# Token weight rows written in four copies and spread by transfers, expert 1's transposes dropped

**Profiler page.** How to read it: one execution, slowest core, us unless ns; L and a number is a source line. 1 busy time by engine, 2 the same in 40 slices (tenths; PEclk the granted TensorE clock), 3 DMA queues, 4 the chain that set the end, 5 groups by cost and what they waited for, 6 DMA issues and landing times.

```text
span 199.0 us, 3339 instructions
## 1 busy us (share of the span) xinstructions
PE 194.6 (98%) x1194; PEld 161.0 (81%) x1194; DVE 133.8 (67%) x297; ACT 92.6 (47%) x194; POOL 1.7 (1%) x11
## 2 busy tenths in 40 slices
PE   8999999999999999999999999999999999999993
PEld 7846846546556759999999999999999999999993
DVE  0577352346548687696878867887877878878743
ACT  2315546306306675494545534535436345364440
POOL 3000000000000000000000000000000000000000
PEclk9999999999999999999999999999999999999998
DMA  6999999999999999601888692069189860000003
GB/s 230 380 415 409 403 406 407 408 407 410 404 409 415 407 414 416 263 0 7 27 237 134 173 185 12 3 246 112 8 282 77 27 27 0 0 3 0 0 3 92
DMA packets 11312, 41.09 MB, mean 206 GB/s; under 512 B 1376, under 2 KB 2592, under 8 KB 11296
## 3 DMA queue, kind: packets, MB, share of 16 engines
q1 hardware_dynamic: 11168, 40.76, 66.1%
q10 hardware_dynamic: 128, 0.11, 0.2%
HBM read 39.03 MB, written 0.46 MB: 198 GB/s over the span
## 4 chain that ended last, share of the span: by engine, by line
PE 86%; DMA 8%; SPq 3%; DVE 1%; issue 0%; POOL 0%; POOLq 0%
PE scores L946 30%; PE ptb L984 18%; PE ob L946 8%; DMA rows<-ctx_n 8%; PE scores L1082 8%; PE ob L1059 6%; SPq L298 2%; PE tail L854 2%; PE ptb L846 2%; PE mb L864 1%; PE mb L1045 1%; PE ob L911 1%; PE ptb L875 1%; DVE rows L839 1%; PE mb L911 1%; PE ob L901 1%
## 5 line engine op out<-in xcount | busy, mean ns | idle before, releaser
L490 ACT CAST hhi<-rows 128x448 fp32r<-128x448 f32 (+1 forms) x33 | 18.3, 555 | 49.9 <-DVE rows L771 48.0
L776 DVE TENSOR_TENSOR hlo<-rows,hhi 128x448 fp32r<-128x448 f32 (+1 forms) x33 | 20.1, 611 | 16.5 <-ACT hhi L490 16.2
L946 PE MATMUL scores<-x2hi,whi 128*128 128x448 f32 (+1 forms) x114 | 29.6, 341 | 0.0
L946 PE MATMUL scores<-x2hi,wlo 128*128 128x448 f32 (+1 forms) x114 | 29.3, 338 | 0.0
L946 PE MATMUL scores<-x2lo,whi 128*128 128x448 f32 (+1 forms) x114 | 29.2, 337 | 0.0
L662 DVE TENSOR_TENSOR wlo<-ring,whi 128x768 fp32r<-128x768 f32 x28 | 26.8, 958 | 2.2
L403 ACT CAST whi<-ring 128x768 fp32r<-128x768 f32 x28 | 23.2, 830 | 0.0
L1059 PE MATMUL ob<-rows,probsT 125*56 125x256 f32 x192 | 22.0, 381 | 0.2 <-DMA rows<-ctx_n 0.2
L984 PE MATMUL ptb<-hhi,whi 128*128 128x448 f32 x60 | 21.8, 363 | 0.0
L984 PE MATMUL ptb<-hhi,wlo 128*128 128x448 f32 x60 | 21.7, 362 | 0.0
L984 PE MATMUL ptb<-hlo,whi 128*128 128x448 f32 x60 | 21.6, 360 | 0.0
(11 more groups left out here) (207 smaller groups left out, 256.6 us busy)
## 6 DMA issues: line engine op xcount, KB each, us to landing
rows<-ctx_n SPq DMA_DIRECT2D x24, 512.0 KB, 12.7
ring<-ctx_t SPq DMA_DIRECT2D x24, 500.0 KB, 8.2
ring<-wffn SPq DMA_DIRECT2D x14, 768.0 KB, 12.5
rows<-w32T SPq DMA_DIRECT2D x6, 224.0 KB, 11.2
front<-xw SPq DMA_DIRECT2D x1, 768.0 KB, 4.4
first<-wffn SPq DMA_DIRECT2D x1, 768.0 KB, 15.6
first<-wffn SPq DMA_DIRECT2D x2, 384.0 KB, 15.7
wkv<-wproj SPq DMA_DIRECT2D x1, 512.0 KB, 10.3
```

The source lines that it names most:

```text
L490: act.copy(hhi[u % 2][:, t], hid[u % 2][:, t]).then_inc(hhi_done, 1)
L776: dve.tensor_tensor(hlo[u % 2][:, t], hid[u % 2][:, t], hhi[u % 2][:, t].bitcast(F32), ALU.subtract).then_inc(hlo_done, 1)
L946: ins = mm(dst, w[k], xx[:, k, t], start=n == 0, stop=n == 3 * KD - 1)
```

**Starting point.**

| what | value |
|---|---|
| time, median of 3 runs | 200.88 us (200.83 to 200.96) |
| profiled execution: its time, its span | 200.79 us, 199.0 us |
| TensorE matmul busy, of the span | 194.6 us (98%) |
| VectorE busy | 133.8 us (67%) |
| ScalarE busy | 92.6 us (47%) |
| share of TensorE in the chain that ended last | 86% |
| granted TensorE clock, mean | 0.997 |
| row transfers `rows<-w32T` | 6 of 224.0 KB, median 11.2 us from issue to landing |

**Reference program.**

```python
probs = jax.nn.softmax(x @ router_w.T, axis=-1)
w = _top_p_weights(probs, TOP_P)
for e in range(n_exp):
    g = jax.nn.silu(x @ gate_w[e].T)
    u = x @ up_w[e].T
    y = g * u @ down_w[e].T
    out = out + y * w[:, e:e + 1]
```

**Change tried.** The router's product `rw8` is written with each token's eight weights four times side by side, so the transpose into `ptb[1]` and the copy into `w32T` have 32 partitions, `i * 8 + e` holding copy i of expert e. The row of an expert is now spread by four transfers, each reading another copy and writing 32 of the 128 partitions. Expert 1 gets its row in this way too, ahead of expert 2; its four transposes and its ScalarE copy go.

```diff
+COPIES = 4
-        w32T_bank = ptb[1][0:E, 0:TOK]
+        w32T_bank = ptb[1][0:COPIES * E, 0:TOK]
-        w32T = sb("w32T", [E, TOK])
+        w32T = sb("w32T", [COPIES * E, TOK])
-        rw8 = sb("rw8", [P, PAIRS, E])
+        rw8 = sb("rw8", [P, PAIRS, COPIES, E])
-        wb_in = [sem(f"wb_in{e}") for e in range(2, E)]
+        wb_in = [sem(f"wb_in{e}") for e in range(1, E)]
             def load_weight_rows(e):
-                one = w32T[e:e + 1, :].rearrange("r (a t) -> r a t", a=1).broadcast_to([1, P, TOK])
-                sp.dma_start(wbs[e], one).then_inc(wb_in[e - 2], 16)
+                m = P // COPIES
+                for i in range(COPIES):
+                    one = w32T[i * E + e:i * E + e + 1, :].rearrange("r (a t) -> r a t", a=1).broadcast_to([1, m, TOK])
+                    sp.dma_start(wbs[e][i * m:(i + 1) * m, :], one).then_inc(wb_in[e - 1], 16)
...
             sp.wait_ge(w32T_ready, 1)
+            load_weight_rows(1)
             for e in range(2, E):
                 load_weight_rows(e)
...
             router_rows_to_sbuf()
             silu(9)
-            weights_to_sbuf(1)
             hidden_hi(0)
...
-                dve.tensor_tensor(rw8[0:PT, lo:hi, :], keep[0:PT, 0:n, :], pn[0:PT, 0:n, :], ALU.mult).then_inc(rw8_ready, 1)
+                kept, share = [w[0:PT, 0:n, :].rearrange("p n (a e) -> p n a e", a=1).broadcast_to([PT, n, COPIES, E])
+                               for w in (keep, pn)]
+                dve.tensor_tensor(rw8[0:PT, lo:hi, :, :], kept, share, ALU.mult).then_inc(rw8_ready, 1)
...
                 if u % IC == 0:
-                    dve.wait_ge(*((wb_in[e - 2], 16) if e >= 2 else (wb_ready, e + 1)))
+                    dve.wait_ge(*((wb_in[e - 1], COPIES * 16) if e >= 1 else (wb_ready, 1)))
...
-                    transpose(w32T_bank[:, n * PT:(n + 1) * PT], rw8[0:PT, n, :], w32T_ps if n == PAIRS - 1 else None)
+                    transpose(w32T_bank[:, n * PT:(n + 1) * PT], rw8[0:PT, n, :, :].rearrange("p a e -> p (a e)"), w32T_ps if n == PAIRS - 1 else None)
...
             weight_rows(0)
             router_rows()
-            weight_rows(1)
             up(9)
```

More of the change, by code:

```diff
@@ L1016, in weight_rows @@
                 for n in range(PAIRS):
-                    transpose(wb_ps[e][:, n * PT:(n + 1) * PT], rw8[0:PT, n, e:e + 1].broadcast_to([PT, P]),
+                    transpose(wb_ps[e][:, n * PT:(n + 1) * PT], rw8[0:PT, n, 0, e:e + 1].broadcast_to([PT, P]),
                               wb_ps_ready if n == PAIRS - 1 else None)
```

**Forecast.** From about 84 us on TensorE was taken to bound the kernel; dropping four transposes gives 200.88 - 0.39 = 200.49 us, other terms nothing. Likeliest 200.50 us, range 200.35 to 200.85.

**After the run.** The kernel needs nearly the same time, 0.22% less.

| | before | after |
|---|---|---|
| median of 11 runs | 200.87 us (200.64 to 201.07) | 200.36 us (199.77 to 200.66) |
| ratio to before, 95% interval | | 0.9978 (0.9971 to 0.9986) |
| profiled execution: its time, its span | 200.79 us, 199.0 us | 199.77 us, 198.0 us |

The kernel is 0.22% faster, that is about 0.44 us, and the interval puts the gain between 0.28 and 0.58 us (the medians themselves differ by 0.51 us).

The account below looks back on a forecast made before the run.

Parts of the forecast that it names:

- the spacing of the groups of transposes: In TensorE's queue, second group starts at 91.49 us, third at 91.88 us: dropping four transposes gains 0.39 us, whole.
- The largest of the chances: Chances on the kernel's time: faster by over 0.2% 0.42, within 0.2% 0.48, slower by over 0.2% 0.10.
- off the path: Expert 1's ScalarE copy (about 0.5 us) and VectorE's wider router product lie off TensorE's path and give or take nothing.
- large slack: Expert 1's row transfers: reading from four partitions should be faster than the fastest of before, 10.1 us, leaving large slack.
- One step: Expert 1's row must land some 10.4 us after first issue; a transfer of 10.1 us just makes it.
- the slack: Between VectorE's last product with expert 1's row (104.40 us, 0.63 us long) and down matmuls at 105.49 us: about 0.3 us.
- The way to slower: Splitting brings no speed, rows land after 11.2 us or later, down matmuls stall about a microsecond; near 201.5 us; slower: 0.10.

**Why the prediction was right, and where a step of it failed.**

The main cause is that four transposes left TensorE's queue in a part of the kernel where TensorE never idles (it is busy for 100.40 of 100.40 us there before). From the router's transposes to the output rows TensorE took 100.40 us before and 100.02 us after, 0.38 us less, and with eight such transposes put back it took 100.78 us. The prediction took 0.39 us from the spacing of the groups of transposes and passed it whole to the end: 200.49 us, against 200.36 us measured, whose interval (a gain of 0.28 to 0.58 us) contains it. What the medians show beyond 0.38 us lies within that interval and was not traced to anything. It brought the measured time to 0.01 us above the lower end of the stated range (200.35 us), so that the time fell inside owes something to luck; the 0.38 us found inside the kernel is what bears the forecast out. The largest of the chances, 0.48, was on a time within 0.2% of before, and the measured gain was 0.22%.

That the dropped ScalarE copy and the wider router product are off the path was right. With the copies and split transfers in place but expert 1's transposes and copy kept, the kernel took 200.81 us against 200.77 us before, and the stretch was 100.40 us again.

That reading four partitions would be faster and leave large slack was right too. Row transfers ran at 77 GB/s in the changed kernel and at about 30 GB/s from one partition, whether by one transfer or by four; expert 1's row was whole some 4.5 us before VectorE took it. The Trainium skill, "SBUF — State Buffer", Door 1: The DMA port swizzle, says that bits of the partition number pick one of 16 DMA ports and gives 27.2 GB/s for each; by its table the four copies, eight partitions apart, sit on four ports. The trace comes near one port's rate from one source, at 30 and 32 GB/s somewhat above that figure, and four sources reached 77 GB/s, less than four times it. That the port and not the single partition sets the rate is not shown: whether two partitions of one port would do as well was not tried, nor one transfer that reads all four copies.

One step failed: that even a transfer as slow as the fastest of before, 10.1 us, would just make it. With one copy and the transposes still dropped, expert 1's row landed 10.6 us after its issue, VectorE started 0.59 us late, TensorE lost 0.38 us by it, and the kernel took 200.88 us, with the stretch back at 100.40 us. Two terms of the step were too kind. The 10.1 us was one landing read off one execution, that of the first row transfer of before, which had a weight load behind it in the queue; with one copy, expert 2's row was issued 0.6 us behind it. Whether that or a spread between executions made the half microsecond is not shown. And the slack was put at about 0.3 us, though the rows that it was read from have 105.49 - (104.40 + 0.63) = 0.46 us between the last product and the down matmul, while the run shows 0.59 - 0.38 = 0.21 us. So the row had to land some 10.6 - 0.38 = 10.2 us after its issue, not 10.4 us, and a landing of 10.1 us would have had 0.1 us of room. The split was no mere margin: in these runs it is a condition of the gain.

The way to slower, that splitting brings no speed and the row comes late, was seen in the right place, but its size, a stall of about a microsecond and 201.5 us, was too large. With four transfers that all read one copy, expert 1's row was whole 10.7 us behind the first issue, where 11.2 us or more was feared, and the kernel took 200.98 us. Its stretch was 100.48 us, a stall of 0.46 us against the changed kernel: the gain was eaten, and 0.08 us of the stretch beyond it.

**What to carry to other kernels.**

Where one engine never idles, work taken out of its queue is worth its spacing in the queue (0.38 us here, not the 0.55 us that the group's row gives as its length), provided that what replaces it arrives in time; compare the arrival with the moment at which the consumer will want it after the gain, and count on the slow landings, not on the fastest. A row that was spread over the partitions from one partition of SBUF moved at about 30 GB/s here, and from four at 77 GB/s: write such a row several times, and let each transfer read another copy. For changes of half a microsecond, compare two profiles over the stretch behind a common event, since the start of the execution alone moved by 0.6 us here.

**What the runs showed of the hardware.**

Cutting a row's spread into four transfers that read the same partition brought no speed: the kernel took 200.98 us (ratio to before 1.0004 to 1.0022) against 200.88 us (1.0000 to 1.0017) with one transfer, and these intervals overlap. Read from four partitions, the same four transfers moved 77 GB/s in place of about 30 GB/s.

A group of four transposes is 0.55 us long in the timeline but took 0.38 us of TensorE's time, as the next matmuls start before the group's end (at 91.19 us, behind a group that starts at 90.87 us); eight took 0.76 us.

The issues cost too, about 0.6 us each on SyncE's queue, though nothing waited for them in the changed kernel. Its source view gives their shortest, median and longest duration in ns:

```profile
L305 SPq DMA_DIRECT2D rows<-w32T x28: 507/591/997, 92.0 to 148.9; - x28
```
